# Making the low-half one-hot rows of a graph kernel on ScalarE instead of VectorE

## The chip, the cores and the metric

The kernel runs on one core of a Trainium2 chip. The metric is the device time of one execution in microseconds (us). The engines are named as in the profile: PE is TensorE (its weight loads are shown apart as PEld), DVE is VectorE, ACT is ScalarE, POOL is GpSimd, and SP is SyncE, which here only issues DMAs. Each engine runs its own list of instructions in order and waits on semaphores for the others.

## The reference, cut to what matters

```python
# 3125 nodes with 256 features, 50000 edges sorted by dst
msgs = features[edge_src] * edge_weight[:, None]        # features = layernorm(x)
agg  = segment_sum(msgs, edge_dst, num_segments=3125)
x    = x + agg @ W.T + b
# then, on layernorm(x): a shared three-layer MLP and four experts of three layers,
# top 2 of 4 by a softmax gate, mixed by a second softmax over the two kept gates
x    = x + shared(layernorm(x)) + gated_experts(layernorm(x))
```

Everything is in float32. The edges' sources are random, so the message step gathers 50000 rows.

## The kernel before, in words

First, in about 36 us, x is turned, multiplied by the centred W, scaled by the rows' standard deviations, kept in `xn_all` (25 tiles of 128 nodes) and stored to a table in HBM, `normalised_rows`. After that there are two ways to the sums over edges, and one pipeline behind both.

**Gathered nodes** (the first 2368). POOL issues 300 indirect DMAs (L788 for the first 36, L804 for the other 264), one for each chunk of 128 edges. Each reads a column of 128 indices (`src_all`) and brings 128 rows into `rows`. Twelve chunks are a batch. `rows` holds three batches (`RING`), so a batch's gathers wait until PE is done with the batch three before it (`s_used`). For each batch DVE makes one-hot weights `select` (L1513 and L1517) and place rows (L1525), PE multiplies (L1081, into `window_ps`), ACT copies the result out (`windows`, L889), and a later product with `place` (L1117) puts it at its nodes.

**Dense nodes** (the other 757, in three units D0 to D2). For these a 128-column matrix of weights from all source nodes to the unit's nodes, `dense`, is built, and `xn_all` is multiplied by it (L1145). A source number is split into a high part (which of 25 tiles) and a low part (which of 128 rows). For every window of 128 edges, `low_1h` is the one-hot row of the low part, and `high_node` the product of the one-hot row of the high part, that of the node in the window, and the edge's weight. PE multiplies the two (`build_group`, L1134), and ACT copies the result into `dense` (`copy_built`, L908). Four windows are a group; there are 39 groups, 13 for each unit. `low_1h` and `high_node` have three buffers, so group k waits for the build of group k - 3 (`s_built`). In the kernel before, DVE makes all of it in `onehots(k)`, five instructions without a pause between them: L1557, L1560, L1563, L1565 (`low_1h`) and L1569 (`high_node`).

**Units.** 11 gathered units (G0 to G10, of up to 256 nodes) and the three dense ones then go through the layers: residual, normalisation, turn (L1157), gates and first layer (L1167, L1181), second (L1190, L1194), third (L1228 to L1231), with ACT and DVE steps between them. At most three units are open.

**Order.** A planner, `schedule()`, runs when the kernel is built. It has a table of costs and of times when things are due, picks for PE, ACT, DVE and SP which step is next, and writes the four lists in `ORDER`. The instructions on the chip follow these lists in order. The costs of the planner are numbers in the source and no measurement of the run.

## Time and profile before

| | |
|---|---|
| median of 3 runs | 433.89 us (433.39 to 435.86) |
| the profiled execution, its own time | 437.05 us |
| its span, first to last instruction | 435.3 us |
| mean granted share of the TensorE clock | 0.94 |
| PE busy | 373.9 us (86%) |
| DVE busy | 251.9 us (58%) |
| ACT busy | 154.0 us (35%) |
| POOL busy | 310.4 us (71%) |

The profile is of one execution. Its own time is 1.75 us more than its span, and 3.16 us more than the median of the runs. Busy time counts what an engine executes, without the waits and without what its sequencer does; POOL's time to issue the next instruction is therefore not in its 71%. A busy PE is not PE at its peak, since matmuls are pipelined.

### The profile page before, as it was taken

The page shows a single profiled execution, that of the slowest core. Times are in us where ns is not written, and L with a number is a line of the kernel's source. Part 1 is how long each engine was busy: PE and PEld are TensorE (multiplying, and loading weights), DVE is VectorE, ACT ScalarE, POOL GpSimd, SP SyncE. Part 2 cuts the span into 40 slices and gives each one's busy share as a digit, 9 for nine tenths or more (in the row PEclk, how much of TensorE's full clock was granted, in tenths as well). Part 3 has the DMA queues.
Part 4 walks back from the last instruction along what each step waited for, and adds up shares of the span by engine and source line. Part 5 has one row for each costly group of instructions (what it writes and reads, how often), then busy time and mean ns, then how long its engine had stood idle before and what let it go on. Part 6 is the DMA issues. An engine that isn't in the chain of part 4 may idle for free.

```text
span 435.3 us, 7573 instructions
## 1 busy us (share of the span) xinstructions
PE 373.9 (86%) x2385; PEld 292.6 (67%) x2385; DVE 251.9 (58%) x998; ACT 154.0 (35%) x326; POOL 310.4 (71%) x312
## 2 busy tenths in 40 slices
PE   6998649499998999769999999998979869679884
PEld 5785428378777897548788887776857555455662
DVE  6889979686446999523247956523345352432532
ACT  3674226132222545013215543321343422234521
POOL 7777788878777887777777877777777777777000
PEclk9999898689999999969999999999998988969968
DMA  7987494444445434433343243434334343433100
GB/s 216 360 252 212 109 273 115 94 100 91 108 105 130 98 75 125 120 103 105 108 126 106 83 124 106 124 110 129 102 102 130 103 125 110 126 105 109 36 4 22
DMA packets 51204, 53.12 MB, mean 122 GB/s; under 512 B 29518, under 2 KB 41306, under 8 KB 51162
## 3 DMA queue, kind: packets, MB, share of 16 engines
q0 software_dynamic: 14400, 39.34, 31.4%
q1 hardware_dynamic: 32794, 9.73, 9.6%
q10 hardware_dynamic: 3968, 3.54, 2.5%
q8 instruction: 21, 0.34, 0.3%
q14 instruction: 21, 0.17, 0.1%
HBM read 46.10 MB, written 6.48 MB: 121 GB/s over the span
## 4 chain that ended last, share of the span: by engine, by line
POOL 54%; PE 17%; issue 17%; DVE 6%; ACT 3%; DMA 2%; ACTq 0%; POOLq 0%; DVEq 0%
POOL rows L804 51%; PE hid_ps L1181 4%; POOL rows L788 3%; PE window_ps L1081 2%; PE tok_ps L1230 2%; PE agg_ps L1117 2%; PE tok_ps L1228 1%; PE mid_ps L1167 1%; PE build_ps L1026 1%; DMA dst_i<-in_dst_tail 1%; DVE row_stats L1455 1%; PE agg_ps L1026 1%; PE hid_ps L1190 1%; PE hid_ps L1194 1%; ACT h L943 1%
## 5 line engine op out<-in xcount | busy, mean ns | idle before, releaser
L804 POOL DMA_INDIRECT rows<-normalised_rows,src_all x264 | 270.6, 1025 | 80.4 <-issue 80.4
L1145 PE MATMUL agg_ps<-xn_all,dense 128*128 128x256 f32 (+1 forms) x300 | 70.5, 381 | 0.0
L1145 PEld LDWEIGHTS agg_ps<-xn_all,dense 128*128 128x128 f32 (+1 forms) x300 | 55.0, 188 | 9.9 <-issue 2.5
L1081 PE MATMUL window_ps<-rows,select 128*32 128x256 f32 x600 | 41.3, 401 | 13.0 <-DMA rows<-normalised_rows,src_all 10.7
L943 ACT ACTIVATE h<-hid_ps,b_sb 128x256 f32<-128x256 f32 (+3 forms) x84 | 32.8, 443 | 50.0 <-PE hid_ps L1181 50.0
L1181 PE MATMUL hid_ps<-xt,ew_sb 128*128 128x256 f32 (+3 forms) x224 | 48.8, 366 | 1.1 <-ACT h L943 1.1
L788 POOL DMA_INDIRECT rows<-in_x,src_first x36 | 37.4, 1038 | 10.9 <-issue 10.4
L1181 PEld LDWEIGHTS hid_ps<-xt,ew_sb 128*128 128x128 f32 x224 | 39.6, 198 | 7.7 <-issue 2.4
L1081 PEld LDWEIGHTS window_ps<-rows,select 128*32 128x32 f32 x600 | 18.8, 114 | 30.2 <-issue 18.6
L1513 DVE TENSOR_TENSOR select<-slots,rel 128x384 f32<-128x384 f32 (+1 forms) x26 | 14.0, 540 | 37.5 <-PE window_ps L1081 37.3
L889 ACT ACTIVATE windows<-window_ps 128x256 f32<-128x256 f32 (+1 forms) x26 | 10.0, 384 | 69.1 <-PE window_ps L1081 69.1
L1181 PE MATMUL hid_ps<-xt,sw_sb 128*128 128x256 f32 (+3 forms) x112 | 29.9, 420 | 0.0
L1230 PE MATMUL tok_ps<-ew_sb,h 128*128 128x256 f32 (+2 forms) x100 | 29.2, 420 | 0.0
L1134 PE MATMUL build_ps<-high_node,low_1h 128*128 128x125 f32 x154 | 22.4, 291 | 6.5 <-DVE high_node L1569 5.3
L1735 DVE TENSOR_TENSOR y<-tok_ps,x 128x512 f32<-128x512 f32 (+1 forms) x14 | 8.9, 632 | 30.7 <-PE tok_ps L1231 30.7
L1565 DVE TENSOR_TENSOR low_1h<-iota,lo_f 128x512 f32<-128x512 f32 (+1 forms) x39 | 26.2, 672 | 0.0
L1134 PEld LDWEIGHTS build_ps<-high_node,low_1h 128*128 128x128 f32 x154 | 20.3, 202 | 8.6 <-DVE high_node L1569 6.5
L1569 DVE TENSOR_TENSOR high_node<-high_1h,node_1h 128x500 f32<-128x500 f32 (+1 forms) x39 | 25.7, 660 | 0.0
L1117 PE MATMUL agg_ps<-windows,place 128*128 128x256 f32 (+1 forms) x100 | 24.2, 385 | 1.4 <-ACT windows L899 0.7
L1181 PEld LDWEIGHTS hid_ps<-xt,sw_sb 128*128 128x128 f32 x112 | 22.2, 225 | 2.4
L1230 PEld LDWEIGHTS tok_ps<-ew_sb,h 128*128 128x128 f32 (+2 forms) x100 | 20.8, 208 | 4.1 <-issue 0.8
L1117 PEld LDWEIGHTS agg_ps<-windows,place 128*128 128x128 f32 (+1 forms) x100 | 18.3, 190 | 5.8 <-ACT windows L889 1.8
(171 smaller groups left out, 585.7 us busy)
## 6 DMA issues: line engine op xcount, KB each, us to landing
rows<-normalised_rows,src_all POOLq DMA_INDIRECT x264, 2.8
x_sb<-in_x SPq DMA_DIRECT2D x6, 512.0 KB, 9.9
normalised_rows<-xn_all ACTq DMA_DIRECT2D x6, 512.0 KB
out<-y SPq DMA_DIRECT2D x10, 256.0 KB
records<-in_rec SPq DMA_DIRECT2D x156, 1.5 KB
rows<-in_x,src_first POOLq DMA_INDIRECT x36, 3.0
ew_sb<-in_ew SPq DMA_DIRECT2D x1, 512.0 KB
x_sb<-in_x SPq DMA_DIRECT2D x2, 256.0 KB
```

The source lines that it names most:

```text
L788: pool.indirect_dma_start(rows[:, b * BATCH + pos, :], None, x[:, :], bass.IndirectOffsetOnAxis(ap=src_first[:, c:c + 1], axis=0)).then_in ...
L804: pool.indirect_dma_start(rows[:, b % RING * BATCH + pos, :], None, table[:, :], bass.IndirectOffsetOnAxis(ap=src_all[:, c:c + 1], axis=0) ...
L943: last = act.activation(u.h1[:, m, 0:tok], by_half(u.hid_ps[k % 2])[:, m % 2, 0:tok], ACT.Relu, bias=b1_sb[:, m:m + 1])
L1081: last = pe.matmul(window_ps[SLOT * g:SLOT * (g + 1), 0:D], select[:, b % RING, j, :], rows[:, b % RING * BATCH + pos, :], start=(i == 0), ...
L1117: last = pe.matmul(sums_of(unit)[:, t * D:(t + 1) * D], place[0:full, b % KEEP, at:at + P], windows[0:full, b % KEEP, :], start=(b == batc ...
L1134: last = pe.matmul(built_in(k)[:, j * width:(j + 1) * width], low_1h[:, k % RING, j, :], high_node[:, k % RING, j, :, :].rearrange("p h n ...
L1145: last = pe.matmul(dense_ps[0:r, t * D:(t + 1) * D], dense[:, h, t * P:t * P + r], xn_all[:, h, :], start=(h == 0 and t == 0), stop=(h == ...
L1181: last = pe.matmul(by_half(u.hid_ps[b % 2])[:, m % 2, 0:tok], w, u.xt[:, k, 0:tok], start=(k == 0), stop=(k == KD - 1))
L1230: pe.matmul(o, u.h2[:, 1 + k, c], ew3_sb[:, k, :], start=False, stop=False)
L1513: dve.tensor_tensor(chosen, slots[:, :].unsqueeze(1).to_broadcast(shape), rel[:, :, :].rearrange("p w t -> p (w t)")[:, c].unsqueeze(2).to ...
L1565: dve.tensor_tensor(low, iota[:, 0:P].unsqueeze(1).to_broadcast([P, n, P]), lo_f[:, c].unsqueeze(2).to_broadcast([P, n, P]), ALU.is_equal)
L1569: dve.tensor_tensor(high_node[:, r, 0:n, :, :], high.unsqueeze(3).to_broadcast(both), node.unsqueeze(2).to_broadcast(both), ALU.mult).then ...
```

## The change

`low_1h` is no longer made by DVE. A new step of ACT, `low_halves(k)`, makes it: four activations over 128 columns, one for each window, give |low - column|, and one activation over all 512 columns gives max(0, 1 - that), which is 1 where the column is the low part and 0 elsewhere. The second waits for the first four on a semaphore of its own (`s_away`). PE's build of a group now waits for DVE's part (`s_onehot`) and ACT's part (`s_low`). The planner gets the step `low` on ACT with a cost of 1.75, and its cost for DVE's part falls from 1.55 to 1.0, so all four lists come out anew. The semaphores of the general path (not run here) are shared with others to make room for the two new ones.

```diff
-    nxt = {... "build": 0, "built": 0, "onehot": EARLY,
+    nxt = {... "build": 0, "built": 0, "onehot": EARLY, "low": EARLY,
...
-                offer(needs(at("onehot", k), at("built", k - BANKS) if k >= BANKS else 0.0,
+                offer(needs(at("onehot", k), at("low", k), at("built", k - BANKS) if k >= BANKS else 0.0,
...
+            i = nxt["low"]
+            if i < len(GROUPS):
+                offer(needs(at("build", i - RING) if i >= RING else 0.0, at("records", block_of(*GROUPS[i]))),
+                      5, ("low", i), 1.75)
...
-                      5, ("onehot", i), 1.55)
+                      5, ("onehot", i), 1.0)
...
+            def low_halves(k):
+
+                v, g = GROUPS[k]
+                n = min(GROUP, WINDOWS[v] - g * GROUP)
+                at = REC0[v] + g * GROUP
+                if k >= RING:
+                    act.wait_ge(s_built, k - RING + 1)
+                act.wait_ge(s_parts, block_of(v, g) + 1)
+                for j in range(n):
+                    last = act.activation(low_1h[:, k % RING, j, :], iota[:, 0:P], ACT.Abs, scale=-1.0,
+                                          bias=lo_f[:, at + j:at + j + 1])
+                last.then_inc(s_away, 1)
+                act.wait_ge(s_away, k + 1)
+                act.activation(low_1h[:, k % RING, 0:n, :], low_1h[:, k % RING, 0:n, :], ACT.Relu,
+                               scale=-1.0, bias=1.0).then_inc(s_low, 1)
...
                 pe.wait_ge(s_onehot, k + 1)
+                pe.wait_ge(s_low, k + 1)
...
-                dve.tensor_tensor(low, iota[:, 0:P].unsqueeze(1).to_broadcast([P, n, P]),
-                                  lo_f[:, c].unsqueeze(2).to_broadcast([P, n, P]), ALU.is_equal)
```

Three places in the engines' lists show what moves. The line numbers of the two kernels differ; L1582, L1585, L1588 and L1592 after are L1557, L1560, L1563 and L1569 before.

DVE, one group in the second stretch of builds, where a unit's experts' outputs are weighted next (`h`), before:

```order
L1557 TENSOR_TENSOR node_1h<-iota,wn_f 128x20
L1560 TENSOR_TENSOR high_1h<-iota,hi_f 128x100
L1563 TENSOR_TENSOR node_1h<-node_1h,records 128x20
L1565 TENSOR_TENSOR low_1h<-iota,lo_f 128x512
L1569 TENSOR_TENSOR high_node<-high_1h,node_1h 128x500
L1727 TENSOR_TENSOR h<-h,tok_ps 128x512
```

and after:

```order
L1582 TENSOR_TENSOR node_1h<-iota,wn_f 128x20
L1585 TENSOR_TENSOR high_1h<-iota,hi_f 128x100
L1588 TENSOR_TENSOR node_1h<-node_1h,records 128x20
L1592 TENSOR_TENSOR high_node<-high_1h,node_1h 128x500
L1750 TENSOR_TENSOR h<-h,tok_ps 128x512
```

The instruction between the weight product (L1563, L1588) and `high_node` is gone, so `high_node` now stands right behind the instruction whose result it waits for.

ACT, in the second stretch of builds, around the turned rows of D0 (`xt`), before:

```order
L908 ACTIVATE dense<-build_ps 128x4x25x5
L908 ACTIVATE dense<-agg_ps 128x4x25x5
L924 ACTIVATE xt<-mid_ps 128x512
L908 ACTIVATE dense<-build_ps 128x4x25x5
L930 ACTIVATE ex<-low 128x8
```

and after (L946 is the line of `xt`, L930 of the copy into `dense`, L911 of `windows`, L952 of `ex`):

```order
L946 ACTIVATE xt<-mid_ps 128x512
L930 ACTIVATE dense<-agg_ps 128x4x25x5
L930 ACTIVATE dense<-build_ps 128x4x25x5
L883 ACTIVATE low_1h<-iota,lo_f 128x128 x4
L887 ACTIVATE low_1h<-low_1h 128x512
L911 ACTIVATE windows<-window_ps 128x256
L883 ACTIVATE low_1h<-iota,lo_f 128x128 x4
L887 ACTIVATE low_1h<-low_1h 128x512
L883 ACTIVATE low_1h<-iota,lo_f 128x128 x4
L887 ACTIVATE low_1h<-low_1h 128x512
L930 ACTIVATE dense<-agg_ps 128x4x25x5
L952 ACTIVATE ex<-low 128x8
```

Between D0's turned rows and its gates, ACT now makes the low halves of three groups, and the batch's `windows` copy stands among them.

PE, in the third stretch of builds, where unit G4 is between its first and its second layer, before:

```order
L1134 MATMUL agg_ps<-high_node,low_1h 128x125 x4
L1134 MATMUL build_ps<-high_node,low_1h 128x125 x4
L1190 MATMUL hid_ps<-h,sw_sb 128x256 x2
L1194 MATMUL hid_ps<-h,ew_sb 64x256 x4
L1203 MATMUL mid_ps<-ident_b,parts 79x128 x2
```

and after (L1159 is the build, L1105 the batch's product):

```order
L1159 MATMUL agg_ps<-high_node,low_1h 128x125 x4
L1159 MATMUL build_ps<-high_node,low_1h 128x125 x4
L1105 MATMUL window_ps<-rows,select 32x256 x12
L1215 MATMUL hid_ps<-h,sw_sb 128x256 x2
L1219 MATMUL hid_ps<-h,ew_sb 64x256 x4
L1228 MATMUL mid_ps<-ident_b,parts 79x128 x2
```

The product of batch 13 stands here after the change. Before, it stood behind all builds of the stretch and D1's first layer, 24 rows further on. Batch 8 is moved up in the second stretch in the same way.

## Rows read from the trace of the kernel before

**Rows 1.** The page's chain of work that ended last, by engine

```profile
POOL 54%; PE 17%; issue 17%; DVE 6%; ACT 3%; DMA 2%; ACTq 0%; POOLq 0%; DVEq 0%
```

**Rows 2.** The page's costliest groups: count | busy us, mean ns | idle before, releaser

```profile
L804 POOL DMA_INDIRECT rows<-normalised_rows,src_all x264 | 270.6, 1025 | 80.4 <-issue 80.4
...
L1565 DVE TENSOR_TENSOR low_1h<-iota,lo_f 128x512 f32<-128x512 f32 (+1 forms) x39 | 26.2, 672 | 0.0
```

**Rows 3.** Timeline of the tail: start us, us, engine, line, op, out<-in [idle before]

```profile
401.58 0.95 POOL L804 DMA_INDIRECT rows<-normalised_rows,src_all  x1 [0.30 <-issue]
...
407.08 1.76 PE L1117 MATMUL agg_ps<-windows,place 128*128 128x256 f32 x6
...
410.23 1.28 ACT L916 ACT_TABLE_LOAD   x1
...
413.75 1.12 ACT L943 ACTIVATE h<-hid_ps,b_sb 128x128 f32<-128x128 f32 x4
```

**Rows 4.** Timeline from 84.9 us, POOL and DVE

```profile
84.92 3.11 POOL L804 DMA_INDIRECT rows<-normalised_rows,src_all  x1 [0.30 <-issue]
85.00 0.67 DVE L1569 TENSOR_TENSOR high_node<-high_1h,node_1h 128x500 f32<-128x500 f32 x1
...
85.68 0.25 DVE L1560 TENSOR_TENSOR high_1h<-iota,hi_f 128x100 f32<-128x100 f32 x1
...
85.86 0.17 DVE L1563 TENSOR_TENSOR node_1h<-node_1h,records 128x20 f32<-128x20 f32 x1
85.94 0.68 DVE L1565 TENSOR_TENSOR low_1h<-iota,lo_f 128x512 f32<-128x512 f32 x1
...
86.55 0.67 DVE L1569 TENSOR_TENSOR high_node<-high_1h,node_1h 128x500 f32<-128x500 f32 x1
...
88.34 0.95 POOL L804 DMA_INDIRECT rows<-normalised_rows,src_all  x1 [0.30 <-issue]
```

**Rows 5.** Timeline from 91.1 us, POOL and DVE

```profile
91.18 0.55 DVE L1513 TENSOR_TENSOR select<-slots,rel 128x384 f32<-128x384 f32 x1
91.23 1.31 POOL L804 DMA_INDIRECT rows<-normalised_rows,src_all  x1 [0.30 <-issue]
91.77 0.56 DVE L1517 TENSOR_TENSOR select<-select,w_all 128x384 f32<-128x384 f32 x1
```

**Rows 6.** Busy time by stretch: length, then PE, PEld, DVE, ACT, POOL busy (count), clock

```profile
36.70:105.40 68.70, 49.95 (x351) 39.23 (x350) 58.93 (x224) 20.73 (x45) 54.85 (x46) 0.88 0.55 139
...
142.70:175.00 32.30, 31.95 (x235) 27.45 (x235) 31.20 (x132) 16.64 (x36) 26.06 (x21) 1.00 0.39 96
...
236.70:252.30 15.60, 15.60 (x116) 13.84 (x114) 14.62 (x51) 8.44 (x16) 12.70 (x10) 1.00 0.29 85
252.30:403.00 150.70, 131.47 (x818) 97.03 (x818) 60.76 (x223) 48.73 (x103) 114.12 (x119) 0.94 0.40 115
```

**Rows 7.** ACT's groups with shapes kept apart: count | busy us, mean ns

```profile
L943 ACT ACTIVATE h<-hid_ps,b_sb 128x256 f32<-128x256 f32 x60 | 25.2, 471 | 37.9 <-PE hid_ps L1181 37.9
...
L889 ACT ACTIVATE windows<-window_ps 128x256 f32<-128x256 f32 x24 | 9.2, 385 | 65.7 <-PE window_ps L1081 65.7
...
L924 ACT ACTIVATE xt<-mid_ps 128x512 f32<-128x512 f32 x10 | 5.9, 594 | 21.1 <-PE mid_ps L1157 21.1
```

**Rows 8.** The instructions of L1565 (`low_1h`) alone by stretch: length, DVE busy (count)

```profile
36.70:105.40 68.70, 10.58 (x16) 0.88 0.55 139
142.70:175.00 32.30, 9.53 (x14) 1.00 0.39 96
236.70:252.30 15.60, 4.95 (x8) 1.00 0.29 85
```

**Rows 9.** Timeline of PE (batch 10; batch 13)

```profile
189.34 2.79 PE L1081 MATMUL window_ps<-rows,select 128*32 128x256 f32 x24 [6.72 <-DMA rows<-normalised_rows,src_all]
...
259.77 1.50 PE L1081 MATMUL window_ps<-rows,select 128*32 128x256 f32 x24
```

**Rows 10.** Timeline of POOL: the first gather of batch 16

```profile
266.23 0.95 POOL L804 DMA_INDIRECT rows<-normalised_rows,src_all  x1 [0.30 <-issue]
```

More of the change, by code:

```diff
@@ L159, in schedule @@
     done.update({("onehot", k): 35.0 + 1.5 * k for k in range(EARLY)})
+    done.update({("low", k): 36.0 + 2.5 * k for k in range(EARLY)})
     open_units = []
     waiting = {"G": list(GATHERED), "D": list(DENSE)}
-    nxt = {"batch": 0, "windows": 0, "select": 1, "place": 1, "build": 0, "built": 0, "onehot": EARLY,
+    nxt = {"batch": 0, "windows": 0, "select": 1, "place": 1, "build": 0, "built": 0, "onehot": EARLY, "low": EARLY,
            "records": 1, "mult": 0, "load": 1, "store": 0, "rowstats": 1, "rowstd": 1, "rowshifts": 1,
@@ L606, in build @@
         s_onehot = sem("s_onehot")
+        s_away = sem("s_away")
+        s_low = sem("s_low")
         s_built = sem("s_built")
@@ L620, in build @@
         s_held = {n: sem(f"s_held_{n}") for n in ("pool", "pe", "dve")}
-        s_gen_rows = [sem(f"s_gen_rows{j}") for j in range(GEN)]
-        s_gen_idx = sem("s_gen_idx")
-        s_gen_rel = sem("s_gen_rel")
-        s_gen_sel = sem("s_gen_sel")
-        s_gen_sum = sem("s_gen_sum")
-        s_gen_add = sem("s_gen_add")
+        s_gen_rows = s_used[0:GEN]
+        s_gen_idx, s_gen_rel, s_gen_sel, s_gen_sum, s_gen_add = s_used[GEN:GEN + 5]
         N_LOADS = 13
@@ L882, in _ @@
             store_table(len(groups) - 1)
+            for k in range(EARLY):
+                low_halves(k)
             def copy_windows(b):
@@ L974, in _ @@
                         copy_built(q)
+                    elif name == "low":
+                        low_halves(q)
                     elif name == "std":
@@ L1555, in onehots @@
                 dve.wait_ge(s_parts, block_of(v, g) + 1)
-                node, high, low = node_1h[:, r, 0:n, :], high_1h[:, r, 0:n, :], low_1h[:, r, 0:n, :]
+                node, high = node_1h[:, r, 0:n, :], high_1h[:, r, 0:n, :]
                 dve.tensor_tensor(node, iota[:, 0:WIN].unsqueeze(1).to_broadcast([P, n, WIN]),
```

## The prediction

> **What bounds the kernel now.** I read the chain of work that ended last first. It lies on POOL for 54% of the span [rows 1], so the gathers are the place to look. The costliest groups say why: 264 of the 300 gathers take 1.025 us each, and the 80.4 us of idle time before them all stand under "issue", 0.305 us each, none under a semaphore [rows 2]. POOL therefore never waits for a slot, a row or an index. It is one unbroken stream of 300 gathers, until 401.58 + 0.95 = 402.5 us [rows 3]. What is behind it (landing, the last batch, merge, units G9 and G10, store) takes the other 435.3 - 402.5 = 32.8 us.
>
> The reader should then look at how long one gather takes. Undisturbed it is 0.95 us [rows 10]; 264 of them would be 250.8 us, and they take 270.6 [rows 2]. So some 20 us of the stream are delay. The timeline shows what delays. The gather at 84.92 takes 3.11 us, and in that time DVE runs `high_node`, then a whole group of one-hot steps back to back until 86.55 + 0.67 = 87.22; the gather ends at 88.03, 0.81 us later [rows 4]. The one at 91.23 meets the two `select` steps: the first ends at 91.73, the second starts at 91.77, and the gather ends at 92.54, 0.81 us after the first one's end, while the second still runs [rows 5]. So the gather, which reads a column of indices, waits for VectorE instructions with two inputs in SBUF, and slips in where these leave a pause of 0.04 us.
>
> The busy time by stretch shows where they fall, the first 36 gathers' included: 54.85 - 46 x 0.95 = 11.2 in the first stretch of one-hot steps, 26.06 - 21 x 0.95 = 6.1 in the second, 12.70 - 10 x 0.95 = 3.2 in the third, together 20.5; in the 150 us behind them only 114.12 - 119 x 0.95 = 1.1 [rows 6].
>
> The Trainium skill (SBUF — State Buffer, Who interferes with whom) says that a VectorE instruction with two SBUF inputs contends with a GpSimd instruction that reads SBUF, and that the later one blocks until the other is through. The trace agrees, with the 3.11 us.
>
> **The gathers' gain.** The change takes 39 instructions of 0.68 us from DVE (26.2 us in all [rows 2]). DVE's own time is worth nothing there: DVE is nearly full in the second and third stretch, but so is PE, which follows it (31.20 and 31.95 of 32.30 us [rows 6]). What counts is the chain that a gather can run into. Before, a group is two instructions of 0.17 and those of 0.25, 0.68 and 0.67, less four overlaps of some 0.08 [rows 4], 1.62 us without a pause, often with the next group behind it. After, `high_node` waits for the instruction just ahead of it, which is the case of the two `select` steps [rows 5]: a chain of 0.43, a pause, and a chain of 0.67. A gather starts every 1.25 us, so a chain of length L costs it on average L x L / 2 / 1.25 for each group: 1.05 us before, 0.07 + 0.18 = 0.25 after. For 39 groups that would be 41 before, where 20.5 are measured (a gather sometimes slips in between `low_1h` and `high_node`), and 9.9 after. Scaled as measured, 20.5 / 41, the rest is 4.9. So the gain lies between 20.5 - 9.9 = 10.6 and 20.5 - 4.9 = 15.6. I take 12.5, nearer to the lower, as `high_node` may run on into other steps.
>
> **What ACT pays.** The four activations over 128 columns with a bias operand are priced by four such in a row, 1.12 us [rows 3]. The one over 512 columns is a copy's 0.594 and a bias operand, which costs 0.471 - 0.385 = 0.086 over 256 columns [rows 7]; with 0.05 for the semaphore between them a group is 1.12 + 0.05 + 0.68 = 1.85 us. Below, without pause and operand, it is 1.71. No row shows ACT reading SBUF at this size; above, four unoverlapped 0.39 (the 256-column copy, for twice the columns) and 0.76 give 2.3. That is 67 to 90 us more on ACT, 72 as I take it.
>
> Whether it is hidden is read by stretch [rows 6], with 16, 14 and 8 groups in them [rows 8]. First: 20.73 + 16 x 1.85 = 50.3 of 68.7, it fits. Second: 16.64 + 14 x 1.85 = 42.5 of 32.3, 10.2 too much. Third: 8.44 + 8 x 1.85 = 23.2 of 15.6, 7.6 too much. Three buffers let ACT be 5.6 us ahead, which leaves 4.6 and 2.0. PE is full in both stretches (31.95 of 32.30, 15.60 of 15.60), so that what it loses there shows as delay of its work: behind a build that waits for its low halves stand the unit's layers, the batches and the dense product, and ACT's copies and DVE's routing wait for those.
>
> Three things take this up. The lists move batches 8 and 13 up into the stretches, as work for PE while it would wait. PE stood still for 6.72 us before batch 10, as its rows were late [rows 9]; with gathers ahead this goes. And from 252.3 to 403 PE has 150.7 - 131.5 = 19.2 us idle [rows 6]. But the gathers ask for 12.5 of these too, since PE has to be through 12.5 us sooner. Slots are near as well: batch 16 needs the slot that batch 13 frees, and found it 266.23 - 260.4 = 5.8 us early (the first third of the product at 259.77 [rows 9, 10]); with gathers 12.5 ahead this holds because batch 13 is moved up by some ten us. I take 4 us for all that PE fails to catch up, between 0 and 12.
>
> The Trainium skill (ScalarE: Activation LUTs, Rules for kernel authors) tells to leave such simple steps to VectorE; by its figures the five activations are an estimated 1.9 to 2.0 us against VectorE's 0.68. That speaks against this change, and the rows give nearly the same price: 1.85. [...]
>
> **The tail.** In the new list G9's first layer goes ahead of the last merge (1.76 us), and the table load for G10's deviation (1.28 us) goes behind G9's first-layer copies [rows 3]. I take -1, between -3 and 0.
>
> **The sum.** -12.5 + 4 - 1 = -9.5 us. The profiled execution, 437.05, would be 427.5; the median of the runs stands 3.16 below it, and the same shift makes 433.89 into 424.4. The bounds give 433.9 - 15.6 - 3 = 415 and 433.9 - 10.6 + 12 = 435.
>
> **Rivals.**
> *The gathers gain nothing.* `high_node`, 0.67 us, still blocks, and if the pause ahead of it lets nothing through, a gather waits as before; or low halves were never what held it. For it: some waits end with `high_node` and not with `low_1h`. Against it: the pause between the `select` steps did let one through. The time is 433.9 less the tail's 1 and what PE loses, 433 to 436. The same section of the Trainium skill (SBUF — State Buffer, Who interferes with whom) also infers that this kind of VectorE instruction didn't hold up DMAs of GpSimd, as writing descriptors needs the other interface; by that rule this rival would come true. The 3.11 us speak against it.
>
> *ACT becomes the bound of the builds (slower).* Its list is in order, so a low half that waits for a build holds up the relus and `windows` copies of the open units, and PE with them. If the lead of three groups is worth nothing, PE loses 10.2 + 7.6 = 17.8 us, and if only half of the 19.2 idle us can be used, the end moves by 17.8 - 9.6 = +8.2, to 442; gathers then wait for slots and their gain is gone. It decides from where the loss is over the 9.6. With the lead used the loss is 16 x price - 22.8, so that takes 2.03 us a group, inside the bounds of the price, or 3 us more of waits.
>
> *The full gain.* PE catches up in its idle time: 433.9 - 14 - 2 = 418.
>
> **Chances.** The forecast with its own range of 419 to 431: 0.52. The full gain: 0.14. Nothing gained or all given back, within 2 us: 0.14. Slower by the builds: 0.20. What a measurement of this kernel can tell from no change is about 0.5%, 2.2 us. Faster is the first two, 0.66. The range of 416 to 438 leaves out the upper part of the slower case and the end of the full gain.
>
> **What would show it.** Right: the mean gather falls from 1.025 to about 0.98 us with still no releaser but "issue"; no gather over 2 us; a group's activations sum to about 1.85; batch 13 starts some ten us earlier; the last gather is at about 390, and 32 us follow. Wrong: gathers that wait for `window_ps`, builds that wait for `low_1h` for more than 10 us in all, or gathers of over 2 us as before.

## The result and the profile after

| | before | after |
|---|---|---|
| median of the timed runs, same chip | 433.70 us (432.14 to 435.86, 10 runs) | 420.49 us (417.65 to 423.92, 10 runs) |
| ratio, 95% interval | 1 | 0.9685 (0.9648 to 0.9722) |
| the profiled execution | 437.05 us | 421.38 us |
| its span | 435.3 us | 419.6 us |

The changed kernel is 3.15% faster, 13.2 us by the medians. Forecast were 424.4 us. Ratios and their intervals, here and below, compare the executions in the chip's fast state alone, while the medians are of all of them, so the two can differ a little. The spans differ by more, 15.7 us, because the profiled execution of before lies 3.4 us above its median and that of after only 0.9.

The chain of work that ended last is still POOL's [rows 1]; here it is after the change:

```profile
POOL 58%; issue 19%; PE 13%; DVE 5%; DMA 2%; ACT 2%; SPq 0%; POOLq 0%; DVEq 0%; ACTq 0%
```

The costliest groups, of POOL and of the new step of ACT (count | busy us, mean ns | idle before, releaser), set against [rows 2]:

```profile
L808 POOL DMA_INDIRECT rows<-normalised_rows,src_all x264 | 259.0, 981 | 80.5 <-issue 80.5
L883 ACT ACTIVATE low_1h<-iota,lo_f 128x128 f32<-128x128 f32 x153 | 48.5, 393 | 3.7 <-issue 2.7
L792 POOL DMA_INDIRECT rows<-in_x,src_first x36 | 35.6, 988 | 11.0 <-issue 10.4
L887 ACT ACTIVATE low_1h<-low_1h 128x512 f32<-128x512 f32 (+1 forms) x39 | 24.3, 622 | 1.2
```

and the first 36 gathers of before, which [rows 2] doesn't have:

```profile
L788 POOL DMA_INDIRECT rows<-in_x,src_first x36 | 37.4, 1038 | 10.9 <-issue 10.4 <-DVE flag L1448 0.3 <-DMA src_first<-in_src 0.3
```

All 300 gathers took 270.6 + 37.4 = 308.0 us before and take 259.0 + 35.6 = 294.6 after, 13.4 less. The issue time is the same, and POOL still waits for nothing else. The reader should see that the whole gain on POOL is in how long a gather takes, and that each figure is that of one execution, the one of before a long one.

The timeline from 86.3 us (start, us, engine, line) shows the pattern that [rows 4] had before the change:

```profile
86.32 1.04 POOL L808 DMA_INDIRECT rows<-normalised_rows,src_all  x1 [0.30 <-issue]
86.37 0.17 DVE L1588 TENSOR_TENSOR node_1h<-node_1h,records 128x20 f32<-128x20 f32 x1
86.57 0.68 DVE L1592 TENSOR_TENSOR high_node<-high_1h,node_1h 128x500 f32<-128x500 f32 x1
```

The weight product ends at 86.54, `high_node` starts at 86.57, and the gather ends at 87.36, 0.82 after the product's end and before `high_node` would have let it go. The longest gather of the run takes 1.42 us, where one took 3.11.

The busy time by stretch (length, then PE, PEld, DVE, ACT, POOL busy (count), granted clock), cut at the stretches in which the builds now lie, answers to [rows 6]:

```profile
36.00:105.00 69.00, 51.69 (x350) 39.98 (x349) 53.65 (x231) 48.90 (x129) 52.85 (x54) 0.85 0.61 158
142.00:184.00 42.00, 41.88 (x310) 35.22 (x313) 32.68 (x139) 40.01 (x104) 32.55 (x32) 1.00 0.43 110
227.00:260.00 33.00, 32.70 (x245) 27.11 (x245) 21.21 (x88) 29.99 (x81) 25.38 (x26) 1.00 0.39 110
260.00:389.00 129.00, 116.43 (x704) 86.28 (x702) 52.82 (x192) 42.39 (x86) 97.92 (x103) 0.93 0.40 116
```

The second and third stretch are 42 and 33 us long instead of 32.3 and 15.6, since batches and a merge are put between the builds. ACT is busy for 40.0 of the 42, and PE for 41.9: the builds are spread out, but PE lost nothing by it. PE's waits for low halves are one of 3.5 us (us in total, times, longest):

```profile
PE build_ps L1159 <- ACT low_1h L887: 3.5, 1, 3.5
```

The product of batch 13 starts on PE at

```profile
235.03 1.50 PE L1105 MATMUL window_ps<-rows,select 128*32 128x256 f32 x24
```

24.7 us earlier than in [rows 9]. The tail, from the end of the last gather to the end of the span, is 30.4 us instead of 32.8. Its row in the view of stretches, before:

```profile
402.50:435.30 32.80, 24.02 (x136) 17.71 (x134) 12.25 (x60) 10.88 (x30) 0.03 (x1) 0.83 0.07 21
```

and after:

```profile
389.20:419.60 30.40, 22.59 (x136) 16.55 (x136) 12.56 (x60) 11.00 (x30) 0.00 (x0) 0.88 0.07 22
```

So the span's 15.7 us are 402.5 - 389.2 = 13.3 of the gathers and 2.4 of the tail. Part of the latter may be the clock, 0.88 against 0.83.

### The profile page after: what moved, and what is told of

It is laid out like the page before. It is cut to its first block, busy times and chain, and to the rows that moved or that the text cites. A ratio compares the mean times of both kernels' runs of the same rounds, so it can differ in the third digit from the quotient of the medians.

```text
span 419.6 us, 7775 instructions
## 1 busy us (share of the span) xinstructions
PE 374.6 (89%) x2385; PEld 293.8 (70%) x2385; DVE 234.7 (56%) x959; ACT 217.1 (52%) x518; POOL 297.0 (71%) x312
## 3 DMA queue, kind: packets, MB, share of 16 engines
q0 software_dynamic: 14400, 39.34, 32.5%
## 4 chain that ended last, share of the span: by engine, by line
POOL 58%; issue 19%; PE 13%; DVE 5%; DMA 2%; ACT 2%; SPq 0%; POOLq 0%; DVEq 0%; ACTq 0%
POOL rows L808 56%; PE hid_ps L1206 3%; POOL rows L792 2%; PE build_ps L1050 1%; PE window_ps L1105 1%; PE agg_ps L1141 1%; PE tok_ps L1255 1%; DMA x_sb<-in_x 1%; DVE stats L1344 1%; DVE row_stats L1480 1%; PE agg_ps L1050 1%; PE mid_ps L1192 1%; DMA rows<-normalised_rows,src_all 1%; PE hid_ps L1037 1%; PE tok_ps L1253 1%
## 5 line engine op out<-in xcount | busy, mean ns | idle before, releaser
L808 POOL DMA_INDIRECT rows<-normalised_rows,src_all x264 | 259.0, 981 | 80.5 <-issue 80.5
L965 ACT ACTIVATE h<-hid_ps,b_sb 128x256 f32<-128x256 f32 (+3 forms) x84 | 32.8, 442 | 40.7 <-PE hid_ps L1206 40.6
L883 ACT ACTIVATE low_1h<-iota,lo_f 128x128 f32<-128x128 f32 x153 | 48.5, 393 | 3.7 <-issue 2.7
L1206 PE MATMUL hid_ps<-xt,ew_sb 128*128 128x256 f32 (+3 forms) x224 | 50.3, 373 | 0.0
L1206 PEld LDWEIGHTS hid_ps<-xt,ew_sb 128*128 128x128 f32 x224 | 40.7, 204 | 7.1 <-issue 2.7
L1105 PE MATMUL window_ps<-rows,select 128*32 128x256 f32 x600 | 41.0, 398 | 2.9 <-DVE select L1542 2.8
L792 POOL DMA_INDIRECT rows<-in_x,src_first x36 | 35.6, 988 | 11.0 <-issue 10.4
L911 ACT ACTIVATE windows<-window_ps 128x256 f32<-128x256 f32 (+1 forms) x26 | 9.9, 381 | 45.3 <-PE window_ps L1105 45.3
L1105 PEld LDWEIGHTS window_ps<-rows,select 128*32 128x32 f32 x600 | 18.0, 112 | 18.6 <-issue 5.8
L1206 PE MATMUL hid_ps<-xt,sw_sb 128*128 128x256 f32 (+3 forms) x112 | 30.4, 424 | 0.0
L1255 PE MATMUL tok_ps<-ew_sb,h 128*128 128x256 f32 (+2 forms) x100 | 28.3, 409 | 0.0
L1159 PE MATMUL build_ps<-high_node,low_1h 128*128 128x125 f32 x154 | 22.9, 295 | 4.8 <-ACT low_1h L887 3.5
L1592 DVE TENSOR_TENSOR high_node<-high_1h,node_1h 128x500 f32<-128x500 f32 (+1 forms) x39 | 26.1, 669 | 1.3
L1159 PEld LDWEIGHTS build_ps<-high_node,low_1h 128*128 128x128 f32 x154 | 21.5, 210 | 7.0 <-issue 6.3
L1743 DVE COPY mix_t<-mid_ps 79x256 bf16<-79x256 bf16 (+3 forms) x14 | 3.8, 268 | 39.4 <-PE mid_ps L1228 39.4
L887 ACT ACTIVATE low_1h<-low_1h 128x512 f32<-128x512 f32 (+1 forms) x39 | 24.3, 622 | 1.2
```

Of the source, the lines that this page charges most:

```text
L792: pool.indirect_dma_start(rows[:, b * BATCH + pos, :], None, x[:, :], bass.IndirectOffsetOnAxis(ap=src_first[:, c:c + 1], axis=0)).then_in ...
L808: pool.indirect_dma_start(rows[:, b % RING * BATCH + pos, :], None, table[:, :], bass.IndirectOffsetOnAxis(ap=src_all[:, c:c + 1], axis=0) ...
L883: last = act.activation(low_1h[:, k % RING, j, :], iota[:, 0:P], ACT.Abs, scale=-1.0, bias=lo_f[:, at + j:at + j + 1])
L887: act.activation(low_1h[:, k % RING, 0:n, :], low_1h[:, k % RING, 0:n, :], ACT.Relu, scale=-1.0, bias=1.0).then_inc(s_low, 1)
L965: last = act.activation(u.h1[:, m, 0:tok], by_half(u.hid_ps[k % 2])[:, m % 2, 0:tok], ACT.Relu, bias=b1_sb[:, m:m + 1])
L1105: last = pe.matmul(window_ps[SLOT * g:SLOT * (g + 1), 0:D], select[:, b % RING, j, :], rows[:, b % RING * BATCH + pos, :], start=(i == 0), ...
```

## The experiments

**Theory A** is that of the prediction: a gather waits while VectorE runs instructions with two inputs in SBUF one behind the other, and the change breaks these chains. The rivals: the new lists alone gain (theory B: batches 8 and 13 moved up, slots free sooner); VectorE's freed time gains, whatever kind of instruction is taken from it (theory C); and, for what the change costs, ACT is or isn't near to being the bound. The runs come from several chips, each with the kernel before beside them, so ratios are compared across runs and times only on one chip. In all of them "last gather" is the end of the last one in the profile, and "excess" the sum of all that gathers take over 0.95 us each (24.0 before, 10.6 after, gathers under 0.95 counted as none).

**1. The new lists with the old work.** PE, ACT, DVE and SP follow the new lists; `low_1h` is made by VectorE in the old instruction at the old place, and ACT's step is empty.

```diff
             def low_halves(k):
-                ...
+                pass
...
-                pe.wait_ge(s_low, k + 1)
...
+                dve.tensor_tensor(low, iota[:, 0:P].unsqueeze(1).to_broadcast([P, n, P]),
+                                  lo_f[:, c].unsqueeze(2).to_broadcast([P, n, P]), ALU.is_equal)
                 dve.wait_ge(s_node_1h, k + 1)
```

> The changed kernel's lists on all engines, but the low halves are made by VectorE as before, and ScalarE's step does nothing. Theory A (a gather waits for VectorE instructions with two SBUF inputs, and the low halves lengthened that chain): the gathers stay as long as before, mean of the 264 about 1.02 us, the last one at about 401 us, and the time is 430 to 436 us. Theory B (the gain comes from the new lists): the time is near the changed kernel's 420 us.

Measured: 433.48 us, ratio 1.0022 (0.9994 to 1.005). The gathers' group:

```profile
L808 POOL DMA_INDIRECT rows<-normalised_rows,src_all x264 | 269.6, 1021 | 80.4 <-issue 80.4
```

The mean gather is that of before, 1.02. The lists alone gain nothing. But part of what before and after differ by is there already. The first 36 gathers took less than the 37.4 us of before:

```profile
L792 POOL DMA_INDIRECT rows<-in_x,src_first x36 | 34.9, 970 | 11.1 <-issue 10.4
```

All 300 took 269.6 + 34.9 = 304.5 us in this profile, the excess is 20.6 and the last gather ends at 399.3. With the same lists, the changed kernel's 294.6 is therefore 9.9 us less, and not 13.4. This profiled execution was the shortest of its twelve (430.67 us) and that of before a long one, so the other 3.5 us may lie in the executions and not in the lists.

**2. The old lists with the new work.** The planner of before; the new step is put into ACT's old list as soon as a buffer is free and the records are split.

```diff
+        while put < len(GROUPS):
+            if put >= RING and ("built", put - RING) not in out:
+                break
...
+            out.append(("low", put))
+            put += 1
...
+ORDER["act"] = with_lows(ORDER["act"])
```

> The planner and the lists of before; into ScalarE's list each group's low halves are put as soon as the buffer is free and the records are split, and VectorE makes none. Theory A: the gathers get as short as in the changed kernel, mean 0.97 to 0.99 us, the last at 388 to 393 us, and the time is 418 to 426 us. Theory B: the lists of before keep the time at 430 us or more.

Measured: 461.85 us, ratio 1.0548 (1.0461 to 1.0636), far from the expected gain. The gathers themselves are short, but POOL waits for slots:

```profile
L825 POOL DMA_INDIRECT rows<-normalised_rows,src_all x264 | 258.6, 980 | 116.1 <-issue 79.9 <-PE window_ps L1122 36.3
```

With batch 8 and batch 13 still behind the builds, and the builds slowed by ACT, the gathers run out of slots for 36.3 us. These are two waits, of 22.1 us ahead of the first gather of batch 11 and 14.1 ahead of that of batch 16, whose slots batches 8 and 13 free. So the moved batches are part of the gain, though worth nothing by themselves. The run doesn't show how much of the loss comes from where `with_lows` puts the step in ACT's list, which no planner chose.

**3. The old kernel with low halves of one input.** Instead of one comparison of two broadcast tensors, four comparisons of `iota` with a pointer operand, still on VectorE.

```diff
-                dve.tensor_tensor(low, iota[:, 0:P].unsqueeze(1).to_broadcast([P, n, P]),
-                                  lo_f[:, c].unsqueeze(2).to_broadcast([P, n, P]), ALU.is_equal)
+                for j in range(n):
+                    dve.tensor_scalar(low_1h[:, r, j, :], iota[:, 0:P],
+                                      lo_f[:, c.start + j:c.start + j + 1], None, ALU.is_equal)
```

> The kernel of before in everything, with low_1h made by VectorE in four instructions over 128 columns with one SBUF tensor and one scalar per partition, in place of one with two tensors. VectorE's load stays or grows (about 0.8 us a group), ScalarE's stays. Theory A: a gather does not wait for these, mean 0.97 to 0.99 us, the time 417 to 425 us. Theory C (the gain comes from VectorE having less to do): the time stays at 430 to 436 us or rises.

Measured: 430.56 us, ratio 0.9923 (0.989 to 0.9956); excess 14.1, last gather at 393.1. The gathers came out as theory A has it, the time did not: 3.3 us by the ratio instead of some ten. The chain of work that ended last has left POOL:

```profile
PE 60%; DVE 23%; SPq 6%; issue 5%; ACT 3%; DMA 2%; DVEq 0%; ACTq 0%
```

**4. The old kernel with `low_1h` first in its group.** The same instructions, the same engine, the old lists; only the place within the group.

```diff
+                dve.tensor_tensor(low, ...)
                 dve.tensor_tensor(node, ...)
                 dve.tensor_tensor(high, ...)
                 dve.tensor_tensor(node, node, ...)
-                dve.tensor_tensor(low, ...)
                 dve.tensor_tensor(high_node ...)
```

> The kernel of before, with the same five VectorE instructions of a group, but low_1h first, so that high_node stands right behind the product it waits for, and the chain of 1.62 us falls into one of about 1.06 and one of 0.67 with a pause between. Theory A with the pause: the mean wait of a group falls by some 40 percent, 20 us to about 12, the time is 424 to 430 us. If only the number of instructions counts and not the pause: 432 to 435 us.

Measured: 430.49 us, ratio 0.9945 (0.9918 to 0.9973); excess 12.8, last gather at 391.8. The chain of work that ended last:

```profile
PE 65%; DVE 16%; SPq 6%; issue 6%; ACT 4%; DMA 2%; ACTq 0%; DVEq 0%
```

and the gathers' group:

```profile
L804 POOL DMA_INDIRECT rows<-normalised_rows,src_all x264 | 261.8, 992 | 80.5 <-issue 80.5
```

Nothing was taken from VectorE, and the gathers lost half of their excess: it is the order of instructions that holds them. By the ratios shorter gathers soon stop paying with the old lists. Where the rest goes isn't shown. Both profiled executions (3 and 4) are the shortest of their twelve, 3 us under the median, and in them the span fell as far as the last gather moved (425.7 and 425.9 us against 435.3); what held the others back isn't in them. The chain on PE alone doesn't show it either: runs 6, 8 and 11 have it too and gain 12 us or more.

**5 and 6. The changed kernel with dead work on VectorE**, in the place that `low_1h` had: once the old comparison of two tensors (into a tile that is no longer read), once a reduction over as many elements with one input. Nothing is left out in either.

```diff
+                dve.tensor_tensor(dead, iota[:, 0:P].unsqueeze(1).to_broadcast([P, n, P]),
+                                  lo_f[:, c].unsqueeze(2).to_broadcast([P, n, P]), ALU.is_equal)
```

> The changed kernel with one instruction more on VectorE, where low_1h was made: the same comparison of two SBUF tensors over 512 columns, into a tile that nothing reads. ScalarE still makes the low halves. Theory A (a gather waits for the whole unbroken chain of VectorE instructions with two SBUF inputs): the gathers are as long as before again, mean about 1.02 us, and the time is 430 to 436 us. If ScalarE's or the lists' part made the gain: about 420 us.

```diff
+                dve.tensor_reduce(smaller_n[:, 0, 0:n], iota[:, 0:P].unsqueeze(1).to_broadcast([P, n, P]),
+                                  AX_X, ALU.max)
```

> The changed kernel with one instruction more on VectorE at the same place, of about the same length (0.6 to 0.7 us), which reads one SBUF tensor: a maximum over 512 columns that nothing uses. Theory A: gathers do not wait for it, it even lets one in between the product and high_node; mean of the 264 at most 0.985 us, the time 418 to 424 us. Theory C (VectorE's load is what counts): 428 us or more, as with two inputs.

Measured on one chip: with two inputs 431.7 us, ratio 0.9879 (0.9819 to 0.9938); with one input 422.27 us, 0.9716 (0.9675 to 0.9756). The gathers' groups, two inputs first:

```profile
L808 POOL DMA_INDIRECT rows<-normalised_rows,src_all x264 | 269.6, 1021 | 80.4 <-issue 80.4
```

```profile
L808 POOL DMA_INDIRECT rows<-normalised_rows,src_all x264 | 259.0, 981 | 80.4 <-issue 80.4
```

The reduction takes 0.67 us for each group, as the comparison does, and delays nothing: 981 ns is what the changed kernel has without it. The comparison brings back the old 1021, and the last gather ends at 401.0 instead of 390.1. With the same lists and nearly the same busy time on VectorE (253.3 and 252.0 us), the second input decides. The time did not come back in full: with gathers as slow as before, run 5 is still 1.2% faster. Three of its six executions took 428.5 to 429.3 us and three 434.1 to 435.5; the profiled one is of the first kind, with a tail of 26.5 us at a granted clock of 1.00 (before: 32.8 at 0.83). The gathers are not the cause of this rest, and run 1, as slow on POOL, doesn't have it. One gather of the first of these runs shows how far such a chain reaches:

```profile
86.22 3.10 POOL L808 DMA_INDIRECT rows<-normalised_rows,src_all  x1 [0.30 <-issue]
86.30 0.67 DVE L1595 TENSOR_TENSOR high_node<-high_1h,node_1h 128x500 f32<-128x500 f32 x1
...
87.24 0.68 DVE L1591 TENSOR_TENSOR smaller<-iota,lo_f 128x512 f32<-128x512 f32 x1
87.84 0.67 DVE L1595 TENSOR_TENSOR high_node<-high_1h,node_1h 128x500 f32<-128x500 f32 x1
```

It ends at 89.32, 0.81 after the end of the second `high_node` at 88.51: the same 0.81 as in [rows 4].

**7. The changed kernel with the old order of the tail.** For six pairs of steps of G9 and G10 the later step is put ahead of the earlier one in the lists.

```diff
+swap("pe", ("l1a", G9), ("merge", G10))
+swap("act", ("h1a", G9), ("std", G10))
+swap("act", ("h1b", G9), ("gex", G9))
+...
```

> The changed kernel, with the order of units G9 and G10 behind the last batch put back to that of before on TensorE, ScalarE and VectorE (the last merge ahead of G9's first layer, G10's deviation ahead of G9's first copies). If the new order gave the 2.3 us by which the tail is shorter: 421.5 to 423.5 us, the stretch from the last gather's end to the end 31.5 to 33 us. If that was TensorE's clock in the tail: 420 to 421 us, 30 to 31 us.

Measured: 424.12 us, ratio 0.9729 (0.9694 to 0.9765), against 0.9685 for the changed kernel and 0.9672 in its second measurement (run 12). The tail's new order would gain 0.4 to 0.6%, some 2 us, but the intervals overlap, so this isn't clear of the noise. Its row from the last gather on:

```profile
389.50:422.90 33.40, 24.75 (x138) 17.95 (x136) 12.48 (x60) 10.88 (x30) 0.00 (x0) 0.78 0.07 20
```

**8. The new lists with one-input low halves on VectorE.** Runs 1 and 3 joined; ACT's new step is empty.

```diff
             def low_halves(k):
-                ...
+                pass
...
+                for j in range(n):
+                    dve.tensor_scalar(low_1h[:, r, j, :], iota[:, 0:P],
+                                      lo_f[:, c.start + j:c.start + j + 1], None, ALU.is_equal)
                 dve.wait_ge(s_node_1h, k + 1)
```

> The changed kernel's lists, with low_1h made by VectorE in the four one-input instructions, and nothing by ScalarE. Theory D (with the lists of before the gain of shorter gathers was held back by slots, batch 16 found its slot only 1.5 to 2.7 us early there; the lists make room): 418 to 424 us, slots found more than 10 us early. If the one-input instructions themselves cost what they save, through VectorE's longer groups: 428 to 431 us as with the lists of before.

Measured: 420.75 us, ratio 0.9643 (0.96 to 0.9686), excess 10.8, last gather at 389.4. This is the changed kernel's time with ACT left out of it. VectorE pays 33.8 us for the 153 comparisons and has them to spare.

**9. More work on ACT.** Behind the four distances, four more and one of 128 columns, into a tile that nothing reads.

```diff
                 act.wait_ge(s_away, k + 1)
+                for j in range(n):
+                    act.activation(dead[:, j, :], iota[:, 0:P], ACT.Abs, scale=-1.0,
+                                   bias=lo_f[:, at + j:at + j + 1])
+                act.activation(dead[:, GROUP, :], iota[:, 0:P], ACT.Relu, scale=-1.0, bias=1.0)
```

> The changed kernel, with five more activations for each group behind the four distances: four distances again and one of 128 columns, all into a tile that nothing reads any more, an estimated 5 x 0.39 = 2.0 us less overlap, some 1.5 us a group, 58 us in all (from the 0.393 us of a distance after the change). The rival that failed in the prediction, ACT as the bound of the builds, is put to the test here: in the second stretch of builds ACT was busy for 42.9 of 45.0 us after the change, so some 13 groups x 1.5 = 19 us more do not fit. If the theory holds that PE is kept full by other work only as long as ACT's low halves arrive, PE must wait for the low halves of this stretch by 10 to 17 us, and the kernel takes 4 to 15 us more than the changed one (ratio to the kernel before 0.98 to 1.005). If ACT still has slack through the lead of three buffers and the earlier builds, the waits stay under 5 us and the ratio at 0.967 to 0.975. The gathers keep their 0.98 us in both cases.

Measured: 464.63 us, ratio 1.0675 (1.0624 to 1.0726), far over what was expected even for a full ACT. (The profiled execution took 468.5 us, the longest of its six.) The second stretch of builds, and POOL's wait:

```profile
163.00:215.00 52.00, 42.12 (x304) 33.81 (x306) 31.39 (x131) 50.96 (x155) 36.08 (x37) 1.00 0.40 105
```

```profile
POOL rows L808 <- PE window_ps L1111: 40.8, 8, 12.9
```

ACT's busy time rose by 267.8 - 217.1 = 50.7 us and the time by 464.63 - 419.79 = 44.8 (run 12, same chip), where 4 to 15 were expected. ACT is full in the builds (50.96 of 52.0), PE is no longer (42.12), and the gathers wait for slots for 40.8 us. Nearly each microsecond more on ACT is a microsecond of the kernel: the changed kernel had next to no reserve left there. The way was not the one expected: over the whole run the trace puts only 4.9 us of PE's waits down to low halves, where 10 to 17 were expected in this stretch alone, and 10.0 and 7.9 down to ACT's `xt` and `h`. The rival of the prediction, in which a low half holds up the other steps of ACT's list and PE with them, is a true mechanism; its point lies between 1.87 us a group and the 3.2 of this run ((267.8 - 217.1) / 39 more).

**10. No step of a group with two tensors.** Run 8 with `high_node` made by four comparisons too, of the column number with 5 x high part + node, times the weight. Five small steps for each of the 12 blocks of records, not in the cut below, prepare these numbers; three of them have two tensors.

```diff
+                    last = dve.tensor_scalar(high_node[:, r, j, :, :].rearrange("p h w -> p (h w)"),
+                                             iota[:, 0:HI * WIN], hi_f[:, at:at + 1],
+                                             records[:, at, 2:3].bitcast(F32), ALU.is_equal, ALU.mult)
-                dve.tensor_tensor(high_node[:, r, 0:n, :, :], high.unsqueeze(3).to_broadcast(both),
-                                  node.unsqueeze(2).to_broadcast(both), ALU.mult).then_inc(s_onehot, 1)
```

> The lists of the changed kernel, but low halves on VectorE with one input each (four instructions), as in the run before, and high_node made with one SBUF tensor input too: four instructions over 125 columns that compare the column number with 5 x high part + node and multiply by the weight, in place of the product of two one-hot tensors and of the three small steps ahead of it. No step of a group has two SBUF tensor inputs any more. If a gather waits for unbroken chains of two-input steps, what is left of its delay (10.6 us after the change) falls to that of the select pairs and the rest of the kernel, 4 to 7 us, mean gather 0.965 to 0.975; the last gather comes some 4 us earlier, and the time falls to 412 to 418 where the kernel before has 434 (ratio 0.95 to 0.963), if PE follows. If the time is by now set by PE and the slots and not by the gathers, the gathers get shorter but the ratio stays at 0.963 to 0.972.

Measured: 431.62 us, ratio 0.9933 (0.99 to 0.9966), a miss on both counts. The gathers did not get shorter (excess 11.4), and VectorE holds the kernel up: it has 30% of the chain that ended last, where it had 15% in run 8. The four comparisons themselves are no longer than what they replace, 44.3 us in 39 groups or 1.14 us a group, as they overlap (153 of 358 ns make 54.8), where the product and its three small steps take some 1.1; the 60 small steps add up to 10.7 us. VectorE's busy time rose by 272.7 - 259.1 = 13.6 us against run 8, and the ratio by 0.029, some 12.6 us. In the profiled execution (436.06 us, the longest of its twelve), in the second stretch of builds:

```profile
148.00:197.00 49.00, 43.84 (x293) 35.80 (x295) 42.30 (x193) 19.03 (x39) 37.73 (x38) 0.90 0.41 107
```

PE stands for 5 of 49 us here, and ends 41.4 us after the last gather (391.1) instead of 30.4. One row of the timeline contradicts theory A as it was put:

```profile
252.76 0.56 DVE L1528 TENSOR_TENSOR select<-select,w_all 128x384 f32<-128x384 f32 x1
252.94 2.59 POOL L807 DMA_INDIRECT rows<-normalised_rows,src_all  x1 [0.30 <-issue]
253.24 0.35 DVE L1536 TENSOR_SCALAR place<-iota,posn 128x256 f32<-128x256 f32 x1
253.50 0.28 DVE L1738 COPY mix_t<-mid_ps 79x256 bf16<-79x256 bf16 x1
253.70 0.86 DVE L1581 TENSOR_SCALAR low_1h<-iota,lo_f 128x128 f32<-128x128 f32 x4
...
254.48 1.10 DVE L1585 TENSOR_SCALAR high_node<-iota,hi_f,records 128x125 f32<-128x125 f32 x4
```

The gather ends at 255.53; 0.81 before that is 254.72, long after the last instruction with two tensors (253.32). In between VectorE ran nothing but one-input TENSOR_SCALARs and a copy. So such a run without a pause seems to be able to hold a gather as well, which fits run 3, whose excess of 14.1 is no smaller than the 12.8 of run 4, where `low_1h` has two inputs. Mostly it doesn't: a free gather takes 0.14 us before the 0.81, and of the 50 gathers of run 10 that came to this point while only such instructions ran, 40 took no more than 1.0 us. Of the 18 that came to it within the reduction of run 6, none took longer than 0.96.

**11. The new lists with `low_1h` first.** Runs 1 and 4 joined: no instruction added, removed or moved to another engine, against run 1.

```diff
+                dve.tensor_tensor(low, ...)
                 dve.tensor_tensor(node, ...)
...
-                dve.tensor_tensor(low, ...)
                 dve.wait_ge(s_node_1h, k + 1)
```

> The lists of the changed kernel, no new instruction at all: the low halves by VectorE in one instruction with two inputs, as before the change, but moved to the front of the group, so that the step which waits for its forerunner, and so leaves a pause, stands ahead of high_node. With the old lists this order halved the gathers' delay (excess 12.8 us), and gained 0.55%. If the new lists are what lets shorter gathers reach the end (batches 8 and 13 moved up, the units' tail), the ratio is 0.968 to 0.978 here. If the low halves must leave VectorE, or have one input, it is 0.985 to 1.0, and the mean gather stays over 1.0 us.

Measured: 422.16 us, ratio 0.972 (0.9659 to 0.9782); excess 12.8 as in run 4. With the old lists the same order within the group had 0.9945. The gain needs both: gathers that are not held, and the new lists. In the two profiles the last gather ends alike, at 391.8 and 391.4, and what follows is 34.1 us in run 4 and 27.9 here (granted clock 0.83 and 0.94), so the difference lies behind the gathers.

**12. The changed kernel again**, beside runs 9 to 11.

> The changed kernel itself, unedited, on the chip of the other three runs, so that they can be set beside it directly: ratio to the kernel before 0.965 to 0.972 as measured first. If the low halves by one-input steps on VectorE with the same lists gave only the same gain, all theories expect it within 0.5% of their ratio of 0.964.

Measured: 419.79 us, ratio 0.9672 (0.9618 to 0.9725), as first. Its tail, with the last gather at 389.8:

```profile
389.80:422.30 32.50, 24.76 (x133) 18.43 (x132) 11.82 (x59) 10.99 (x30) 0.00 (x0) 0.71 0.07 21
```

No version beat the changed kernel by more than can be told: run 8 is the nearest (0.9643 against 0.9685 and 0.9672, with overlapping intervals).

## Why the prediction was right, and where it was wrong

**What bounds it: right.** POOL's stream set the end before and after, and its delay was what the change could remove. After the change PE is close behind: in runs 6, 8 and 11, which are about as fast, the chain that ended last lies on PE for 76, 63 and 66%. That the gathers gain nothing, the first rival, is excluded by 270.6 and 259.0.

**The gathers' gain, -12.5: near,** 13.4 by busy time and 13.3 by the end of the last gather in the two profiles. In the three stretches of builds the delay was 20.5 [rows 6] and is now 2.5, 2.4 and 1.4, together 6.3, counted by the gathers that start in each: between the 4.9 and the 9.9 of the prediction, where 8 were taken. Outside it went from 308.0 - 285 - 20.5 = 2.5 to 294.6 - 285 - 6.3 = 3.3. That the forecast lies so near is luck in part: it was worked out from one long execution, and against run 1, with the old work in the new lists, the gathers gain 9.9, under the prediction's lower bound of 10.6.

**Why a gather waits: right for this kernel, too narrow as a rule.** Runs 1, 4, 5 and 6 bear it out: old order, old delay; another order, half of it; a second input, all of it again; a single-input reduction of the same length, none. Run 10 speaks against the second input alone. Nor is the pause of 0.04 us all: in run 4 gathers got in at the end of `low_1h` while the next small step had already begun. The 0.81 us hold beyond the two rows of the prediction: of the 50 gathers of before that took over 0.98 us, nine in ten ended within 0.02 us of 0.81 after the end of some VectorE instruction. For 17 this was `high_node`, with 15.2 of the 24.0 us of excess, for 14 `low_1h` with `high_node` already running, with 3.0. After the change 14 gathers ended so behind a `high_node`, and lost only 3.3.

The Trainium skill (SBUF — State Buffer, Who interferes with whom) has both sides of this: by it a reduction on trn2 never contends with GpSimd, and `tensor_scalar` and copies can in some modes. The traces agree with the first by the 981 ns of run 6, and the 2.59 us of run 10 fit the second; no run here isolates the mode. Its inference that a `tensor_tensor` doesn't hold up the writing of descriptors is contradicted, for these gathers with their indices in SBUF, by 1021 against 981 ns in runs 5 and 6.

**ACT's price, 1.85 us a group: right** for a group by itself, (48.5 + 24.3) / 39 = 1.87. ACT's busy time grew by only 217.1 - 154.0 = 63.1 us, less than the 67 of the prediction's lower bound. Neighbouring activations overlap: the 153 distances of 393 ns make 60.1 us and keep ACT busy for 48.5.

**What PE fails to catch up, +4: wrong, the profile shows 0.** This is the step that failed. By the profiles the forecast was -9.5 us and the result -15.7: 4 of the 6.2 are PE's, 1.4 the tail's and 0.8 the gathers'. The medians are 3.9 us apart (424.4 and 420.5), as the profiled execution of after lies nearer to its median than that of before. The step set ACT's 42.5 us of work against the old stretch of 32.3 us, and 23.2 against 15.6. But the new lists draw these stretches out to 42 and 33 us and fill PE's time between the builds with batches and a merge: PE is busy for 41.88 of 42 and 32.70 of 33. Its wait of 6.72 us for rows [rows 9] is gone, as said (the profile of run 12 has 5.0 us of such waits in two places). What ACT needs more was hidden behind work that PE had to do anyway. Run 2 shows the price without the new lists: 1.0548, with POOL waiting for just the slots of batches 8 and 13. The prediction saw the two batches move and counted them as a help against a loss; in the new lists there was none. So the time came out between the forecast and the full gain (418), nearer to the latter.

**ACT as the bound: did not happen, but was near.** Run 9 shows the place: POOL waits for `window_ps`, PE behind builds. The prediction's point of 2.03 us a group wasn't tested itself. The Trainium skill (ScalarE: Activation LUTs, Rules for kernel authors) leaves such steps to VectorE; run 8 agrees: there VectorE takes 33.8 / 39 = 0.87 us a group for them, in another form, and the kernel is as fast.

**The tail, -1: the bound of -3 was nearer.** In the profiles it is -2.4. How much of it is the order isn't shown: run 7 gives some 2 us within the noise. Where the clock is about the same, at 0.81 to 0.83, the tail is 29.6 us with the new order (run 1) and 32.7 to 34.1 with the old one (before, runs 3 and 4); but run 1 as a whole gained nothing.

**What would show it.** The mean gather (0.98), only "issue" as releaser, no gather over 2 us, the last at 389.2 and the waits for `low_1h` (3.5) came as said. Batch 13 came 24.7 us earlier and not ten: the gathers ahead and the place in the list add up. The tail was 30.4 and not 32.

**What stays open.** Runs 3 and 4 gain only 2.4 to 3.3 us by their ratios with gathers about as short as in run 11, which gains 12. The tail's order may be 2 of that. Where the rest is lost in an ordinary execution isn't shown, as both profiles are unusually short ones. Nor is it shown where run 5 gains its 1.2%, and why some ends of VectorE's instructions let a waiting gather in and others don't.

## What to carry to other kernels

Where an engine's stream of indirect DMAs sets the end, look at the spread of one issue's time, and at what another engine runs while a long one lasts: here the kind and the order of VectorE's instructions mattered, and 17 us more of its busy time by themselves did not (run 6). A gain on one stream is only kept if the others can follow, so price a moved step against the lists after the change, not against the old stretches. Before giving an engine more work, see how full it will be where its results are waited for: the same ACT that was 52% busy over the run had next to no reserve in the builds.

## What was not expected of the hardware

The order of five VectorE instructions, with none added or removed, was worth 8 to 11 us of gather time: the excess fell from 24.0 (before) to 12.8 (run 4) with the old lists and from 20.6 (run 1) to 12.8 (run 11) with the new ones.

The tail is mostly shorter where TensorE's granted clock is higher. With the same tail in the lists it was 32.5 us at 0.71 (run 12), 30.4 at 0.88 (after) and, in run 8,

```profile
389.40:417.00 27.60, 20.38 (x133) 15.41 (x131) 12.08 (x59) 11.00 (x30) 0.00 (x0) 0.94 0.08 24
```

27.6 at 0.94. PE waits several times for single steps of ACT and DVE there, and is busy for about three quarters of it; the means lie between the two levels, 1.2 GHz (0.5) and 2.4 GHz (1.0). PE's busy time differs by 4.4 us between these rows (24.76 and 20.38), nearly as much as the tail. It isn't the clock alone: run 1 had 29.6 us at 0.81, run 6 29.1 and run 5 26.5 at 1.00. In the two profiled executions of the changed kernel the tail makes 2.1 of the 2.7 us between their spans; that it makes the spread of the others (417.65 to 423.92) isn't shown.
